# Shift tables built beside the first image's attention, and attention scores in two sets of PSUM banks where no scans run

## The diff under test

- The table building is split into three functions. VectorE makes the bands and taps ("shift_bands") in the first image's transposed scores of group 0, ScalarE the exponentials ("shift_exps") in the scores of group 1, VectorE the normalized tables ("shift_tables") in the transposed scores of group 1. They go to another region of SBUF ("table"). The store to DRAM is issued behind the maxima of group 2, and waited for before the first scan's transfers.
- VectorE zeroes 2,048 more columns at the start.
- In the first image's attention, odd score steps use banks 4 to 7, and a step waits for the maximum two steps back.
- In the last image's layer 3, odd score steps use banks 4 and 5, and a step waits for the exponential two steps back.

```diff
+        table = reg(20 * K1, (POS + PG) * P)
...
             for c in range(NC):
                 early(0, "xa", c, first=None)
-            sp.wait_ge(pre_v.h, 2)
-            sp.dma_start(sx_d, shifts).then_inc(pre_st.h, 16)
-            sp.wait_ge(pre_st.h, 16)
             for ev in in_order(early_events()):
                 if ev[0] in EARLY and ev[0] != "xa":
                     early(0, *ev)
+                if ev == ("mr", 2):
+                    sp.wait_ge(pre_v.h, 3)
+                    sp.dma_start(sx_d, table).then_inc(pre_st.h, 16)
+            sp.wait_ge(pre_st.h, 16)
...
-                    if a % SB:
+                    bank = 0 if scans else 4 * (a % 2)
+                    if a % SB == 0:
+                        pe.wait_ge(lv_sb.h, lv_sb.at(img, g + 1))
+                    elif scans:
                         pe.wait_ge(s_max.h, s_max.at(img, a))
-                    else:
-                        pe.wait_ge(lv_sb.h, lv_sb.at(img, g + 1))
+                    elif a % SB >= 2:
+                        pe.wait_ge(s_max.h, s_max.at(img, a - 1))
...
-                        mm = pe.matmul(ps[:, r, :], q4[HD * r:HD * r + HD, g, qc * P:(qc + 1) * P],
+                        mm = pe.matmul(ps[:, bank + r, :], q4[HD * r:HD * r + HD, g, qc * P:(qc + 1) * P],
...
-                    else:
+                    elif not alone:
                         pe.wait_ge(s3_ex.h, s3_ex.at(img, u))
+                    elif u >= 2:
+                        pe.wait_ge(s3_ex.h, s3_ex.at(img, u - 1))
+                    bank = 4 * (u % 2) if alone else 0
...
-                            mm = pe.matmul(ps[:, hf, :], q3[0:QC3, a, u * P:(u + 1) * P],
+                            mm = pe.matmul(ps[:, bank + hf, :], q3[0:QC3, a, u * P:(u + 1) * P],
...
+            def shift_exps():
+                act.wait_ge(pre_v.h, 2)
+                for which, n in enumerate((PG, POS)):
+                    at = 1024 + which * 8192
+                    for lo, wide in [(at, n * 32)] + [(at + 2048 + 64 * j, n) for j in range(5)]:
+                        act.activation(R_[:, lo:lo + wide], R_[:, lo:lo + wide], ACT.Exp, scale=-2.0).then_inc(pre_a.h, 1)
...
             for ev in in_order(early_events()):
+                if ev == ("S", SB + 1):
+                    shift_exps()
                 early(0, *ev, scans=0)
...
+            def shift_bands():
+              v.memset(table, 0.0)
...
+              ins.then_inc(pre_v.h, 1)
+
+            def shift_tables():
+                v.wait_ge(pre_a.h, 1 + 2 * 6)
...
+                    dst = (table[:, POS * P:] if which == 0 else table[:, 0:POS * P]).rearrange("p (g q y) -> p g q y", q=4, y=32)
+                    for q in range(4):
+                        ins = v.tensor_copy(dst[32 * q:32 * q + 32, :, q, :], expo[32 * q:32 * q + 32, :, :])
+                ins.then_inc(pre_v.h, 1)
...
             v.memset(k2[1], 0.0)
+            v.memset(side(10240, 2 * K1), 0.0)
             v.memset(ones[:, :], 1.0)
             for ev in in_order(early_events()):
+                if ev == ("T", 6):
+                    shift_bands()
+                if ev == ("T", TB + 6):
+                    shift_tables()
                 early(0, *ev, scans=0)
```

More of the change, by code:

```diff
@@ L979, in scan, with late @@
                     mm.then_inc(y_ps.h, 1)
-            def late(img, kind, u=0, last=False):
+            def late(img, kind, u=0, last=False, alone=False):
                 if kind in ("nm", "nv"):
@@ L1123, in _ @@
             for ev in in_order(late_events()):
-                late(B - 1, *ev, last=True)
+                late(B - 1, *ev, last=True, alone=True)
         @block.scalar
@@ L1131, in _ @@
             act.activation(negA[:, :], negA[:, :], ACT.Exp).then_inc(pre_a.h, 1)
-            act.wait_ge(pre_v.h, 1)
[L1133 to L1137, removed]
+            def shift_exps():
[4 more added lines that the diff above has]
+                        act.activation(R_[:, lo:lo + wide], R_[:, lo:lo + wide], ACT.Exp, scale=-2.0).then_inc(pre_a.h, 1)
+            act.wait_ge(pre_v.h, 1)
             def early(img, kind, a=0, j=0, scans=1, first=False):
@@ L1228, in scan, with late @@
                     act.activation(decay[i % len(decay)], dt[:, c, :], ACT.Exp, scale=negA[:, col:col + 1]).then_inc(a_sb.h, 1)
-            def late(img, kind, u=0):
+            def late(img, kind, u=0, alone=False):
                 if kind == "gl":
@@ L1253, in late @@
                         act.wait_ge(s3_tp.h, s3_tp.at(img, u - 1))
-                    act.activation(prob3[u % 2], banks(0), ACT.Exp, bias=se_t[:, 16 + u:17 + u],
+                    act.activation(prob3[u % 2], banks(4 * (u % 2) if alone else 0), ACT.Exp, bias=se_t[:, 16 + u:17 + u],
                                    accum_out=se_t[:, 24 + u:25 + u]).then_inc(s3_ex.h, 1)
@@ L1300, in _ @@
             for ev in in_order(late_events()):
-                late(B - 1, *ev)
+                late(B - 1, *ev, alone=True)
         @block.gpsimd
@@ L1307, in _ @@
             pool.wait_ge(pre_g.h, 1)
-            pool.wait_ge(pre_v.h, 3)
+            pool.wait_ge(pre_v.h, 1)
             pool.tensor_tensor(inv3, tmp_d[:, 0:3], half_neg[:, 0:3], ALU.pow).then_inc(pre_g.h, 1)
@@ L1395, in _ @@
             v.wait_ge(c_in.h, 16 * 14)
-            v.memset(shifts, 0.0)
             sidx, yrow = R_[:, 0:1], R_[:, 32:64]
             kinds = []
[L1400 to L1440, removed]
-                    v.drain()
[L1442 to L1454, removed]
@@ L1455, in _ @@
-            ins.then_inc(pre_v.h, 1)
+            def shift_bands():
+              v.memset(table, 0.0)
+              for which, (n, off) in enumerate(((PG, R_[:, 64:64 + 2 * PG].rearrange("p (g d) -> p g d", d=2)[:, :, 1]),
+                                                (POS, R_[:, 96:96 + 2 * POS].rearrange("p (g d) -> p g d", d=2)[:, :, 0]))):
+                  at = 1024 + which * 8192
+                  expo = R_[:, at:at + n * 32].rearrange("p (g y) -> p g y", y=32)
+                  band = R_[:, at + 4096:at + 4096 + n * 32].rearrange("p (g y) -> p g y", y=32)
+                  taps = [R_[:, at + 2048 + 64 * j:at + 2048 + 64 * j + n] for j in range(5)]
+                  rnd, sub, moved, keep, tot = (R_[:, at + 3072 + 64 * j:at + 3072 + 64 * j + n] for j in range(5))
+                  MAGIC = 12582912.0
+                  v.tensor_scalar(rnd, off, MAGIC, None, ALU.add)
+                  v.drain()
+                  v.tensor_scalar(rnd, rnd, MAGIC, None, ALU.subtract)
+                  v.drain()
+                  v.tensor_tensor(sub, off, rnd, ALU.subtract)
+                  v.drain()
+                  v.tensor_scalar(sub, sub, 0.5, -0.5, ALU.min, ALU.max)
+                  v.tensor_scalar(moved, rnd, sidx, None, ALU.add)
+                  v.drain()
+                  v.tensor_scalar(keep, moved, 0.0, None, ALU.is_ge)
+                  v.tensor_scalar(tot, moved, 31.0, None, ALU.is_le)
+                  v.drain()
+                  v.tensor_tensor(keep, keep, tot, ALU.mult)
+                  v.tensor_tensor(band, moved[:, :, None].to_broadcast([P, n, 32]),
+                                  yrow[:, None, :].to_broadcast([P, n, 32]), ALU.subtract)
+                  v.drain()
+                  v.tensor_tensor(expo, band, sub[:, :, None].to_broadcast([P, n, 32]), ALU.add)
+                  v.drain()
+                  v.tensor_tensor(expo, expo, expo, ALU.mult)
+                  v.tensor_tensor(band, band, band, ALU.mult)
+                  v.drain()
+                  v.tensor_scalar(band, band, 4.5, None, ALU.is_le)
+                  for j in range(5):
+                      v.tensor_scalar(taps[j], sub, float(j - 2), None, ALU.add)
+                  v.drain()
+                  for j in range(5):
+                      ins = v.tensor_tensor(taps[j], taps[j], taps[j], ALU.mult)
+                  kinds.append((n, expo, band, taps, keep, tot))
+              ins.then_inc(pre_v.h, 1)
@@ new lines, in shift_tables @@
+            def shift_tables():
+                v.wait_ge(pre_a.h, 1 + 2 * 6)
+                for which, (n, expo, band, taps, keep, tot) in enumerate(kinds):
+                    v.tensor_tensor(tot, taps[0], taps[1], ALU.add)
+                    for j in range(2, 5):
+                        v.drain()
+                        v.tensor_tensor(tot, tot, taps[j], ALU.add)
+                    v.drain()
+                    v.reciprocal(tot, tot)
+                    v.drain()
+                    v.tensor_tensor(keep, keep, tot, ALU.mult)
+                    v.tensor_tensor(expo, expo, band, ALU.mult)
+                    v.drain()
+                    v.tensor_tensor(expo, expo, keep[:, :, None].to_broadcast([P, n, 32]), ALU.mult)
+                    v.drain()
+                    dst = (table[:, POS * P:] if which == 0 else table[:, 0:POS * P]).rearrange("p (g q y) -> p g q y", q=4, y=32)
+                    for q in range(4):
```

(8 more changed lines are left out.)

## The program it belongs to

```python
# layer 0: attention, 12 heads of 32 channels, 1024 positions
q, k, v = jnp.transpose(qkv.reshape(B, 3, n, d, HW), (1, 0, 2, 4, 3))
attn = jax.nn.softmax(SCALE * jnp.einsum('bnqd,bnkd->bnqk', q, k), axis=-1)
res = jnp.einsum('bnqk,bnkd->bnqd', attn, v)
...
# layer 2: the weights depend on the offsets alone, and not on the image
sub = offset - lax.stop_gradient(off_round)
d = field[None] + sub[:, None, None, :]
kernel = jnp.exp(-jnp.sum(d * d, axis=-1) / (2.0 * SIGMA ** 2))
kernel = kernel / jnp.sum(kernel, axis=(1, 2), keepdims=True)
...
# layer 3: attention with one head of 192 channels
attn = jnp.einsum('bnd,bdm->bnm', q, k) * scale
attn = jax.nn.softmax(attn, axis=-1)
y = jnp.einsum('bcn,bmn->bcm', v, attn).reshape(B, C, H, W)
```

## Where the time went without the edit

| what | value |
|---|---|
| time, median of 3 | 10546.03 us (10542.94 to 10552.59) |
| profiled execution, its own time | 10569.52 us |
| its span in the profile | 10567.7 us |
| TensorE busy | 7395.8 us (70%) |
| VectorE busy | 8085.9 us (77%) |
| ScalarE busy | 4057.7 us (38%) |
| GpSimd busy | 4790.4 us (45%) |
| mean granted TensorE clock | 0.778 |

### Profiler output for the unedited kernel

One profiled execution on the slowest core, in us unless ns is written; L12 is line 12 of the kernel. 1 busy time (PEld: TensorE's weight loads), 2 busy tenths in 40 slices (PEclk: granted clock), 3 DMA queues, 4 the chain that ended last, 5 costly groups with the idle time before them and its releaser, 6 DMA issues.

```text
span 10567.7 us, 101292 instructions
## 1 busy us (share of the span) xinstructions
PE 7395.8 (70%) x33720; PEld 3735.7 (35%) x33720; DVE 8085.9 (77%) x5526; ACT 4057.7 (38%) x4186; POOL 4790.4 (45%) x1990
## 2 busy tenths in 40 slices
PE   5666777677767777677775876767776777767556
PEld 1124333433234333443333432344323433244333
DVE  4447888768886788867888689876888778887992
ACT  2233444334433344334443344433454334433431
POOL 1225564345553455434554356443554345543660
PEclk8676777787878888688776887878787878868657
DMA  1036456644476445754457444674456644575782
GB/s 36 9 118 215 156 175 222 201 164 168 161 248 196 151 160 190 238 191 142 164 188 252 157 157 168 211 225 162 163 169 235 197 164 161 187 234 197 254 268 50
DMA packets 717963, 1875.98 MB, mean 178 GB/s; under 512 B 258897, under 2 KB 274641, under 8 KB 717265
## 3 DMA queue, kind: packets, MB, share of 16 engines
q1 hardware_dynamic: 717392, 1869.00, 53.5%
HBM read 1772.03 MB, written 71.04 MB: 174 GB/s over the span
## 4 chain that ended last, share of the span: by engine, by line
PE 41%; DVE 31%; issue 14%; ACT 7%; DMA 4%; DVEq 2%; SPq 1%; ACTq 1%; POOL 0%; POOLq 0%
DVE R L1651 14%; PE ps L749 8%; DVE ps L1641 7%; PE ps L878 7%; PE ps L975 5%; ACT R L1169 4%; DVE nmx L1571 3%; PE ps L1060 3%; PE ps L887 3%; PE ps L858 3%; PE ps L948 2%; PE ps L1043 2%; PE ps L958 1%; PE ps L843 1%; PE ps L1032 1%
## 5 line engine op out<-in xcount | busy, mean ns | idle before, releaser
L1340 POOL TENSOR_TENSOR R<-R 128x1024 f32<-128x1024 f32 x1536 | 3676.4, 2394 | 4304.6 <-DVE ps L1641 4194.3
L1651 DVE TENSOR_TENSOR_SCAN R<-R,ps 128x1024 f32<-128x1024 f32 x1536 | 3507.8, 2284 | 178.9 <-ACT R L1228 65.8
L1228 ACT ACTIVATE R<-R,negA 128x1024 f32<-128x1024 f32 x1536 | 1749.2, 1143 | 2306.1 <-DVE R L1651 2268.4
L975 PE MATMUL ps<-ident,R 128*128 128x128 f32 x12288 | 2153.8, 336 | 584.0 <-POOL R L1340 542.2
L975 PEld LDWEIGHTS ps<-ident,R 128*128 128x128 f32 x12288 | 1806.8, 175 | 1576.1 <-issue 784.0
L1641 DVE TENSOR_TENSOR ps<-R 128x1024 f32<-128x1024 f32 x1536 | 2025.4, 1319 | 163.0 <-DMA R<-bc_scratch 56.7
L1169 ACT ACTIVATE R<-ps 128x1024 f32<-128x1024 f32 x768 | 784.7, 1022 | 1184.0 <-PE ps L878 1184.0
L858 PE MATMUL ps<-R 32*128 32x512 f32 x3072 | 687.3, 979 | 754.6 <-DVE nmx L1571 662.3
L1571 DVE TENSOR_REDUCE nmx<-ps 128x4 f32<-128x2048 f32 x384 | 877.0, 2284 | 298.8 <-PE ps L858 295.2
L878 PE MATMUL ps<-R 64*128 64x512 f32 x3072 | 917.8, 676 | 204.9 <-ACT R L1169 107.2
L749 PE MATMUL ps<-R 128*128 128x512 f32 (+1 forms) x1824 | 875.3, 638 | 202.2 <-DVE R L1507 142.6
(11 more groups left out here) (156 smaller groups left out, 5622.2 us busy)
## 6 DMA issues: line engine op xcount, KB each, us to landing
R<-bc_scratch SPq DMA_DIRECT2D x3072, 512.0 KB, 4.6
R<-in_x SPq DMA_DIRECT2D x72, 512.0 KB, 7.1
out<-R SPq DMA_DIRECT2D x72, 512.0 KB, 5.2
R<-shift_scratch SPq DMA_DIRECT2D x48, 640.0 KB, 7.6
R<-R SPq DMA_DIRECT2D x192, 128.0 KB
R<-out SPq DMA_DIRECT2D x48, 512.0 KB, 8.4
R<-in_w_qkvo SPq DMA_DIRECT2D x32, 576.0 KB, 6.8
rows_scratch<-R SPq DMA_DIRECT2D x24, 512.0 KB, 7.4
```

What stands on the lines that cost most here:

```text
L975: mm = pe.matmul(ps[:, 4 + b // 4, (b % 4) * P:(b % 4 + 1) * P], state[i % HELD][:, b * P:(b + 1) * P], ident[:, :], start=fresh and i % G ...
L1228: act.activation(decay[i % len(decay)], dt[:, c, :], ACT.Exp, scale=negA[:, col:col + 1]).then_inc(a_sb.h, 1)
L1340: pool.tensor_tensor(state[i % HELD], state[i % HELD], rows_c[slot], ALU.mult).then_inc(hc_sb.h, 1)
L1651: v.tensor_tensor_scan(h, a, b, 0.0, ALU.mult, ALU.add).then_inc(h_sb.h, 1)
```

## Forecast, written ahead of the run

The scan loop, bound mainly by VectorE, was taken as unchanged; in the layer-0 scores TensorE and VectorE take turns. 36 + 98 + 8 = 142 us off 10546 gave 10404 us, range 10380 to 10440.

## Measured

New time over old: 0.9866, so faster.

| | before | after |
|---|---|---|
| median, four runs each | 10547.29 us (10542.94 to 10552.59) | 10408.63 us (10389.34 to 10412.67) |
| span of the profiled execution | 10567.7 us | 10403.3 us |
| TensorE busy | 7395.8 us | 7344.5 us |
| VectorE busy | 8085.9 us | 8089.8 us |
| mean granted TensorE clock | 0.778 | 0.786 |

The changed kernel is 1.3% faster: the ratio is 0.9866, with a 95% interval of 0.9854 to 0.9878, so 141 us (129 to 154 us) of 10547 us went. VectorE is as busy as before, TensorE 51 us less, of which 24 us in the layer-0 scores; most of what went is waiting.

What follows compares the result with a forecast made beforehand.

Steps and rivals of the forecast that it cites:

- 36 us at the start: Start: table building leaves VectorE's path, 39.4 us less 1.8 us for an added memset; 37.6 us go, counted as 36.
- 98 us in the layer-0 scores: First image's attention: matmul hides under the reduction, step from about 4.5 to 2.33 us; 45 x 2.17 = 98 us go.
- 8 us in the last layer 3: Last image's layer 3: of TensorE's 10.9 us wait for exponentials, 8 us go, since transposes still wait for probabilities.
- The way to slower: Banks slow matmul and reduction until alternating gains nothing; tables and store return with about 25 us waits: 10571 us; slower 0.01.
- The clock: Layer-0 scores: a faster TensorE clock in denser scores, allowed for in the range only, with no size given.
- nothing comes back later: First image's attention: tables fit VectorE's waits, a half's 28 us gap holding 23 us bands or 14 us tables; nothing returns.
- the sum of 142 us: Whole kernel: 36 + 98 + 8 = 142 us go, from 10546 to 10404 us.

## Looking back

### Why the prediction was right

The prediction was 10404 us, from three terms, 36 us at the start, 98 us in the layer-0 scores and 8 us in the last layer 3. Measured were 10408.63 us against 10547.29. The main cause is the overlap of matmul and reduction in the first image's layer-0 scores: the kernel before with two sets of banks in these scores alone took 10449.45 us, 101 us less, and the changed kernel with the old wait for the last maximum put back took 10512.86 us, 104 us more.

- The scores. The reading was that TensorE and VectorE took turns on one set of banks, 2.09 us of matmul and 2.29 us of reduction, and that with two sets only the longer would count. That is what happened: the step went from 4.51 to 2.23 us. The term was 98 us by a step of 2.33 us; the reductions run with no gap between them, which made it 102 us. The way to slower that the forecast feared, matmul and reduction slowing each other in the banks, did not come: a reduction took 2.29 us beside matmuls as alone. The Trainium skill, in "PSUM — Partial Sum Buffer", section "Terms", gives as AWS's rule that no two of TensorE, ScalarE and VectorE may access the same bank within the same partition in one cycle. In every kernel run here the waits keep two engines out of one bank, so no run shows the rule itself. What the runs show is that separate banks are not enough: with the banks kept apart and the wait for the last maximum kept, the step was 4.51 us again.
- The clock. TensorE was granted 1.2 GHz all through the old scores (0.50), and 0.68 to 0.76 on the mean in the new ones. The prediction left this out of the sum, rightly: the 16 reductions of a group took 35.81 us in the kernel with the new score banks alone, at a mean of 0.68, and 35.63 us in the full change, at 0.73, since the matmul is hidden at either level. The Trainium skill, in "TensorE: Matmul & The Clock Gate", section "What's actually happening", calls the throttled clock the default that activity releases; the trace agrees, 0.50 where TensorE waited 2.4 us in every step, and more where it waited less.
- The tables. The reading was that the 37 us of VectorE work fit into its waits in the transposed scores, and that the added zeroing costs 1.8 us. The first projection starts 38.3 us earlier, the zeroing took 1.76 us, and VectorE's wait ahead of the division fell from 32.7 to 8.8 us in group 0, while the time from the maxima to that division stayed the same to 0.2 us. With the tables alone moved the scans begin 38.2 us earlier, so the forecast's 36 us was 2 us of caution too many up to there. The kernel as a whole became 31 us faster by that (10519.85 against 10550.57 us, by the interval 13 to 39 us); that nothing comes back later, as the forecast had it, is not shown.
- The last layer 3. This is the term that was mis-sized: 8 us forecast, 13 to 19 us in the traces. The prediction took it from the wait for the exponential alone (10.9 us) and deducted 3 us for transposes that would still wait; the whole 10.9 us went. It also did not look at the matmuls that follow those waits: their busy time fell from 34.1 to 28.7 us, as the groups of 6.65 and 5.40 us went, and the granted clock in the first half of these scores rose from 0.86 to 1.00.
- The sum. The stages that the change touches are some 151 to 157 us shorter in the traces (139.4 us up to the scans, 13 to 19 us in layer 3, less 1.4 us at the very end); the time moved by 141 us, with an interval of 129 to 154 us. The scans between, whose program is unchanged, differ by as much as is missing: 9769 to 9772 us in the three executions with moved tables (the changed kernel, the tables alone, the old wait put back), 9748 and 9752 us in the two variants without, and 9777 us in the kernel before, in an execution that was 22 us over its median. By the medians, too, each kernel with moved tables gained less than its stages (141 us of 151 to 157 in the full change, 31 of 38 with the tables alone, 38 of 50 to 55 with the old wait put back), and the two without did not (101 of 102 with the layer-0 scores alone, 20 of 12 to 17 with the layer-3 scores alone). So roughly 7 to 17 us may come back in the scans when the tables move. The intervals hardly exclude plain scatter, and no run shows a cause. The three terms were together 9 to 15 us too small for their stages, and the time moved less than the stages by about as much. So that the sum of 142 us met the time so closely is partly luck, while the mechanism inside each stage is shown.

### What to carry to other kernels

Where two engines hand one buffer to and fro and each waits for the other in nearly equal parts, a second set of banks can turn the sum of their times into the longer of the two, as here from 4.51 to 2.23 us a step; read both busy times and the wait, multiply by the steps, and check that it is the wait, not only the buffer, that is relaxed. Look for stages where a resource that is scarce elsewhere lies free, such as the prologue and the end of a pipeline. One-time work at the start can go into a long wait of its engine later on. Its price is read by whether that stage grows, and then by whether the whole time moves as far as the stages did.

### What the runs showed of the hardware

The four matmuls of a score step, on 32 rows each (eight records in the trace), took 2.09 us at a granted clock of 0.50, and down to 1.14 us in the new scores, at 1.00. In the old form of the last layer 3 the matmul group behind a wait of 2.55 us took 6.65 us in the kernel before and 5.40 us in two variants, where the others took 3.60 to 3.70 us; in the kernel before one more group, behind a wait of 1.68 us, took 5.40 us. The last projection, 36 matmuls, took 18.74 to 18.78 us in the three executions with the new layer 3 and 17.23 to 17.36 us in the three with the old one, which gives back the 1.4 us at the end; its granted clock was 0.84 in the changed kernel and 0.90 in the kernel before.
